# Undivided float32 operands for the down product of the first four steps of a sorted expert layer

**Profiler page.** How to read it: one execution, slowest core, us unless ns; L and a number is a source line. 1 busy time by engine, 2 the same in 40 slices (tenths; PEclk the granted TensorE clock), 3 DMA queues, 4 the chain that set the end, 5 groups by cost and what they waited for, 6 DMA issues and landing times.

```text
span 154.5 us, 3977 instructions
## 1 busy us (share of the span) xinstructions
PE 123.8 (80%) x1502; PEld 82.2 (53%) x1502; DVE 111.4 (72%) x382; ACT 78.7 (51%) x205; POOL 72.0 (47%) x80
## 2 busy tenths in 40 slices
PE   6676984977799869486987775879999599999971
PEld 2254843434476535373545342558876367698821
DVE  1698985799565992588648778997849895956442
ACT  3046448949578547934463650345394205635430
POOL 1534733763986545665592992940302297000000
PEclk9985799999999999998799999999999959999999
DMA  4999960000000000000000000487003089300501
GB/s 134 310 406 449 435 263 0 0 0 0 6 0 0 0 4 0 0 0 8 0 0 0 0 0 0 195 345 283 0 6 142 0 321 360 144 0 4 208 0 68
DMA packets 3907, 15.81 MB, mean 102 GB/s; under 512 B 432, under 2 KB 1072, under 8 KB 3376
## 3 DMA queue, kind: packets, MB, share of 16 engines
q1 hardware_dynamic: 3888, 15.55, 25.7%
HBM read 7.69 MB, written 0.52 MB: 53 GB/s over the span
## 4 chain that ended last, share of the span: by engine, by line
DVE 46%; PE 21%; ACT 14%; DMA 6%; issue 6%; POOL 5%; DVEq 0%; ACTq 0%; SPq 0%; POOLq 0%
ACT z L424 5%; DVE stats L1006 4%; DMA tile_weights<-w_split 4%; ACT expert_out L497 4%; POOL rstd L340 3%; PE bank L627 3%; DVE w L246 3%; PE bank L634 3%; DVE hidden_lo L1162 3%; PE bank L629 3%; PE bank L628 3%; DVE mean_var L1009 2%; DVE z L1022 2%; DVE hidden_lo L1319 2%; DVE scores_shifted L1068 2%
## 5 line engine op out<-in xcount | busy, mean ns | idle before, releaser
L634 PE MATMUL bank<-ones 128*128 128x512 f16 x105 | 28.9, 416 | 3.5 <-ACT expert_out L497 2.2
L374 POOL TENSOR_TENSOR x_res<-x_res,expert_out 128x512 f32<-128x512 f32 x16 | 20.8, 1300 | 14.0 <-ACT expert_out L497 13.1
L352 POOL TENSOR_TENSOR w_split<-w,w_split 128x512 f16<-128x512 f32 x16 | 18.6, 1185 | 3.5 <-ACT w_split L435 3.5
L340 POOL TENSOR_TENSOR rstd<-var_eps,minus_half 128x4 f32<-128x4 f32 x8 | 8.2, 1021 | 21.8 <-DVE var_eps L1015 17.7
L634 PEld LDWEIGHTS bank<-ones 128*128 128x128 f16 x105 | 10.5, 106 | 14.5 <-issue 5.2
L1319 DVE SCALAR_TENSOR_TENSOR hidden_lo<-bank,hidden_hi 128x512 f16<-128x512 f32 x16 | 11.0, 687 | 9.4 <-ACT hidden_hi L594 9.3
L1162 DVE SCALAR_TENSOR_TENSOR hidden_lo<-bank,hidden_hi 128x512 f16<-128x512 f32 x16 | 11.0, 687 | 9.3 <-ACT hidden_hi L488 9.3
L246 POOL TENSOR_SCALAR w<-slot_row,pos 128x192 f16<-128x192 f16 (+1 forms) x14 | 13.7, 993 | 8.7 <-DVE pos L1259 8.7
L594 ACT ACTIVATE hidden_hi<-bank 128x512 f16<-128x512 f32 x16 | 9.6, 600 | 12.6 <-PE bank L629 12.6
L627 PE MATMUL bank<-w_hi,hidden_hi 128*128 128x128 f16 x64 | 11.5, 220 | 5.4 <-DVE hidden_lo L1162 5.4
L497 ACT ACTIVATE expert_out<-bank,expert_gate 128x128 f32<-128x128 f32 x44 | 12.7, 387 | 3.3 <-DVE expert_gate L1156 3.1
(11 more groups left out here) (215 smaller groups left out, 436.8 us busy)
## 6 DMA issues: line engine op xcount, KB each, us to landing
tile_weights<-w_split SPq DMA_DIRECT2D x14, 512.0 KB, 4.3
w<-in_w_dram SPq DMA_DIRECT2D x2, 2048.0 KB, 16.3
w<-in_w_dram SPq DMA_DIRECT2D x1, 1024.0 KB, 7.4
attn_weights<-in_attn_dram SPq DMA_DIRECT2D x1, 1024.0 KB, 9.4
x_res<-in_x_dram SPq DMA_DIRECT2D x2, 256.0 KB, 3.7
early<-in_early_dram SPq DMA_DIRECT2D x1, 384.0 KB, 4.3
out_dram<-x_res SPq DMA_DIRECT2D x1, 256.0 KB, 3.1
out_dram<-x_res SPq DMA_DIRECT2D x2, 128.0 KB, 1.7
```

The costliest lines, as they stand in the source:

```text
L340: pool.tensor_tensor(half(rs, b), half(va, b), half(nhalf, b), ALU.pow).then_inc(s("rstd"), 1)
L352: pool.tensor_tensor(w1_part(i, 1), w1f[:, i * F1:(i + 1) * F1], w1_part(i, 0), ALU.subtract).then_inc(s("w1_lo"), 1)
L374: pool.tensor_tensor(half(x, b), half(x, b), yg[:, u % 3, :].rearrange("p (k d) -> p k d", k=K), ALU.add).then_inc(s("x2"), 1)
L634: mm(bank[at][:, :], ones16[:, :], ones16[:, :].unsqueeze(1).to_broadcast([P, 4, P]), start=True, stop=True, skip_group_check=True)
```

**Timings so far.**

| what | value |
|---|---|
| profiled execution | 156.27 us |
| its span | 154.5 us |
| TensorE busy | 123.8 us, 80% |
| VectorE busy | 111.4 us, 72% |
| ScalarE busy | 78.7 us, 51% |
| L594, ScalarE, `hidden_hi`, 16 times | mean 600 ns |
| L1319, VectorE, `hidden_lo`, 16 times | mean 687 ns |
| `tile_weights` load on the chain that ended last | starts at 116.03 us, takes 3.34 us |
| granted TensorE clock from 95 to 120 us | 1.00 |

**Task.**

```python
def _L1_ffn_ref(x, w_gate, b_gate, W1, b1, W2, b2):
    ...
    logits = x_flat @ w_gate + b_gate
    probs = jax.nn.softmax(logits, axis=-1)
    route_p = jnp.max(probs, axis=-1)
    route_idx = jnp.argmax(probs, axis=-1)
    h = jnp.einsum('nd,edm->enm', x_flat, W1) + b1[:, None, :]
    h = jax.nn.relu(h)
    y = jnp.einsum('enm,emd->end', h, W2) + b2[:, None, :]
    n = b * t
    out = y[route_idx, jnp.arange(n)] * route_p[:, None]
    return out.reshape(b, t, d)
...
x = x + jnp.tanh(g_ffn[1]) * _L1_ffn_ref(_layernorm(x, axis=-1), ...)
```

**Change tried.** In steps 0 to 3 (tiles 0 to 7 of sample 0) relu writes float32 into `yg`, a buffer of the second block that is free by then; VectorE makes no remainder; and the down product takes, for each chunk, one float32 matmul of the undivided weights and activations in place of three float16 matmuls. The other 12 steps, among them those of the same experts for sample 1, stay as they were. The bias matmul stays.

```diff
+        def fixed(t):
+            return t < X // 2
+
+        def fixed_done(t):
+            return sum(fixed(i) for i in range(t))
...
-                a.activation(hh[:, t % 2, :], h1_bank[t % 2][:, :], ACT.Relu).then_inc(s("h1_hi"), 1)
+                if fixed(t):
+                    a.activation(yg[:, t % 2, :], h1_bank[t % 2][:, :], ACT.Relu).then_inc(s("h1_32"), 1)
+                else:
+                    a.activation(hh[:, t % 2, :], h1_bank[t % 2][:, :], ACT.Relu).then_inc(s("h1_hi"), 1)
...
-                pe.wait_ge(s("h1_lo"), t + 1)
+                if fixed(t):
+                    pe.wait_ge(s("h1_32"), fixed_done(t) + 1)
+                else:
+                    pe.wait_ge(s("h1_lo"), t - fixed_done(t) + 1)
...
                     for c in range(M1):
+                        o = c * P + i % 2 * W
+                        if fixed(t):
+                            last = mm(y, w1[:, 1, i * F1 + c * P:i * F1 + (c + 1) * P], yg[:, t % 2, o:o + W], start=False, stop=c == M1 - 1,
+                                      skip_group_check=True)
+                            continue
                         wh, wl = (weights(t, i, 1, part, c) for part in range(2))
-                        o = c * P + i % 2 * W
                         last = mm3(y, wh, wl, hh[:, t % 2, o:o + W], hl[:, t % 2, o:o + W], start=False, stop=c == M1 - 1)
...
-                dve.wait_ge(s("h1_hi"), t + 1)
-                v.scalar_tensor_tensor(hl[:, t % 2, :], h1_bank[t % 2][:, :], 0.0, hh[:, t % 2, :], ALU.max, ALU.subtract).then_inc(s("h1_lo"), 1)
+                if not fixed(t):
+                    dve.wait_ge(s("h1_hi"), t - fixed_done(t) + 1)
+                    v.scalar_tensor_tensor(hl[:, t % 2, :], h1_bank[t % 2][:, :], 0.0, hh[:, t % 2, :], ALU.max, ALU.subtract).then_inc(s("h1_lo"), 1)
```

**Effect.** The kernel now needs 2.5% more time.

The changed kernel takes 159.65 us (median of 4 runs, 159.31 to 159.79), the kernel before 155.97 us beside it (4 runs, 154.66 to 156.41). The ratio is 1.0247, with a 95% interval from 1.0183 to 1.0311: slower by 3.7 us.

The account below looks back on a forecast made before the run. TensorE was taken to bound the kernel from 104.5 us on: 3.9 us added in four steps, less 0.5 and 0.3 us of absorbed waits, gives +3.1 us. Predicted 159.1 us, range 157.3 to 160.3.

Parts of the forecast that it names:

- The price of a step: Down product, steps 0 to 3: 8 float32 matmuls take 1.68 us, replacing 0.70 us of float16; TensorE gains 0.98 us a step.
- The time that an old wait absorbs in step 0: Before probs on TensorE in step 0: 0.5 us of idle time absorbs half of that step's addition.
- The wait for z in step 3: Before the transposes of z in step 3: another 0.2 to 0.3 us of TensorE's waiting goes.
- VectorE's relief: Four VectorE operations of 0.69 us dropped: probs comes some 0.6 us earlier, nothing else is saved.
- What follows behind: After step 4's down product: the reload of a tile's weights and all of sample 1 shift with TensorE.
- the forecast sum of 3.1 us: Whole kernel: 3.9 us added on TensorE in four steps, less 0.5 and 0.3 us of old waits.
- The way to the other side: Down product: float32 matmul costs only its columns, four times 27 ns; a step gains 0.16 us, time 155.5 us; faster 0.05.

**Why the prediction was right, and the one term that was too small.**

The main cause of the 3.7 us (155.97 to 159.65 us) is the time for which the float32 down product holds TensorE in steps 0 to 3. It takes 1.78 us a step, where 24 float16 matmuls took 0.70 us. Of the 4.3 us that this adds in four steps, two old idle times of TensorE absorbed 0.9 us. The rest, less some gains of 0.1 us, was passed on, since TensorE set the pace there: in the changed kernel it has no idle time from 105 to 120 us, and sample 1 began 3.2 us later. With VectorE's remainder made again beside the float32 matmuls the kernel took 159.49 us, the same; with the remainder left out and the float16 matmuls kept it took 155.16 us. So the slowdown comes and goes with the float32 matmuls.

**The price of a step.** Each float32 matmul is two records in the trace. I took 105 ns a record from eight records of the attention (0.84 us from the first to the next work), with 96 rows and 64 columns, and got 1.68 us a step and 0.98 us more than float16. Measured: 112 ns, 1.78 us and 1.08 us. This is the term of the sum that was clearly off, 0.4 us in four steps. What failed was the average over so short a group. Its last four records already came every 112 ns, 0.45 us from 18.85 to the next work at 19.30:

```profile
18.25 0.19 PEld L688 LDWEIGHTS bank<-early,attn_weights 96*128 96x128 f32 x1
18.46 0.22 PE L688 MATMUL bank<-early,attn_weights 96*128 96x64 f32 x1
...
18.85 0.61 PE L688 MATMUL bank<-early,attn_weights 96*128 96x64 f32 x4
19.30 0.18 PE L627 MATMUL bank<-kq_hi,zT_hi 128*128 128x32 f16 x1
```

The first four took 0.39 us. The likely reason is the start: the first weights began to load 0.21 us before their matmul, behind a matmul with 512 columns. In step 0's down product the first weights began to load 0.05 us before their matmul, and the 16 records at 112 ns each make up the 1.78 us.

**The time that an old wait absorbs in step 0.** I said that 0.5 us of TensorE's idle time before the transposes of probs would go. It did, 0.57 us by the trace: the down product grew by 1.08 us, the transposes moved by 0.51 us, in the changed kernel and with step 0 alone changed, which took 156.63 us.

**The wait for z in step 3.** I said that another 0.2 to 0.3 us of waiting would go before the transposes of z. The transposes of z moved by 3.30 us, step 4's up product before them by 2.56 us: step 3 added 0.74 us, some 0.3 us less than steps 1 and 2, which added 1.04 us each (2.56 less 0.48, over two). With step 0 alone changed this wait stayed at 0.15 us: it absorbs only what is added after step 1, where z's chain begins. Before the change the chain of waits leads back from z to ScalarE's copy of step 1's result at 107.49 us.

**VectorE's relief.** I said that probs would come 0.6 us earlier and that four operations of 0.69 us would save nothing else. Both hold for the changed kernel: probs was started at 103.10 us instead of 103.73 us. But by itself the relief is worth 0.8 us (ratio 0.9947, 0.9909 to 0.9985; 155.16 us with the remainder left out and float16 matmuls kept), mostly since in step 0 TensorE waited for probs behind VectorE's remainder. The float32 matmuls keep TensorE busy past that point, so the change can't collect what half of it would bring.

**What follows behind.** I said that the reload of tile weights and all of sample 1 shift with TensorE. The reload started 3.24 us later, the ranks of sample 1 3.15 us later. Against the forecast sum of 3.1 us this looks exact, though it is so partly by luck: the price was 0.4 us too low, and some small gains of 0.1 us each lay between. From there to the end the changed kernel took 32.5 us and the kernel before 32.1 us, a further 0.4 us for which the forecast had no term. Its cause stays open. The stretch was 0.3 to 0.7 us longer than before in the profiles of all four kernels with a float32 down product, and as long as before (32.1 us) where float16 matmuls were kept and the remainder left out, so chance alone is a poor account of it. In the changed kernel it arose at sample 1's last reload, 3.36 us against 2.98 us. With the remainder made again that reload took only 3.06 us, but TensorE's granted clock was 0.89 from 131 to 133 us, where the kernel before has 1.00. Each kernel has one profile, which can't tell whether the shift of the work brings this about.

**The way to the other side** was that a float32 matmul costs only its columns, 155.5 us. With half the columns the kernel took 159.10 us, and the records still came every 112 ns, so the columns aren't what is paid. The weights are: with 128 weight columns a float32 load lasts 192 ns in the profile, and one record follows the other every 112 ns; with one weight column and the same 64 columns streamed, in the attention of the kernel before, records follow every 55 ns. The float16 loads with 128 columns last 98 ns and follow every 29 ns.

The Trainium skill, in the page "TensorE: Matmul & The Clock Gate", section "Weight-path perf modes — Fast Weight Load (FWL) and DoubleRow", states that the fast weight load is on for 128 weights when the input isn't FP32. The trace agrees: 29 ns from one float16 load to the next, 112 ns for float32. The section "LDWEIGHTS (loading the stationary operand)" of that page prices a load by its columns alone, columns / 1.2 in ns; for 128 columns that is 107 ns, an estimate by that page, close to the measured 112 ns of the float32 records.

**What to carry to other kernels.**

Price a float32 matmul with few columns by its weights: here two records of 112 ns over 128 weight columns, with 32 or with 64 columns streamed, against three float16 matmuls at 29 ns each, even where the exact split costs another engine work. Before work is moved off one engine onto another, look at which of them the next wait ends on: TensorE was full in these steps and VectorE's operation was on the path in only one of them. A part of a change may be worth more than the whole; here the relief of VectorE alone gave 0.8 us (in a kernel that leaves out the low half of the hidden activations), and the whole cost 3.7 us. And read a price from the steady end of a group of records: the average over a short group, 105 ns, hid the 112 ns.

**What I had not expected of the hardware.**

- The float32 records over 128 weight columns are as dear with 32 columns as with 64 (112 ns each), and cost half as much over weights of one column (55 ns).
- The attention's float32 matmuls with 96 rows came every 112 ns in the steady part of their group, as these with 128 rows did.
- The same 512 KB reload of tile weights at the end of sample 1 took between 2.98 and 3.45 us from one kernel's profile to another's, at a place where TensorE waits for it. The spread of 0.47 us is more than half of what leaving out the remainder was worth, so distances between landmarks in the profile told the kernels apart better than total times.
